# A graph network kernel on eight cores: another order of the contraction blocks of the second layer

**Profile.** The page is one execution under the profiler, slowest core; times in us unless marked ns, Lnnn a source line. Parts: engine busy times, 40 slices in busy tenths (PEclk is TensorE's granted clock), DMA queues, the critical chain, the costliest instruction groups (busy, mean ns, idle before and its releaser), DMA issues.

```text
span 83.5 us, 1546 instructions; the slowest of 8 cores (82.6 to 83.5 us)
## 1 busy us (share of the span) xinstructions
PE 71.5 (86%) x560; PEld 55.4 (66%) x560; DVE 52.4 (63%) x153; ACT 29.2 (35%) x70; POOL 33.4 (40%) x57
## 2 busy tenths in 40 slices
PE   4979999148999999699999999998999999999000
PEld 3748788106678867468686868684688888899000
DVE  0030256996488995989979646363120399997970
ACT  6034755790012905655733333153240011211110
POOL 5000006799999999999969420200000000000000
PEclk9999999965579999999999999999999999999996
DMA  0999899987995000000000000000000000014303
GB/s 7 287 190 227 277 353 414 280 101 263 373 403 216 10 0 0 0 12 4 0 0 0 4 0 8 0 0 0 0 0 0 0 8 0 0 80 171 126 17 109
DMA packets 3031, 8.22 MB, mean 98 GB/s; under 512 B 336, under 2 KB 592, under 8 KB 3024
## 3 DMA queue, kind: packets, MB, share of 16 engines
q1 hardware_dynamic: 3024, 8.13, 31.2%
HBM read 7.08 MB, written 1.05 MB: 97 GB/s over the span
## 4 chain that ended last, share of the span: by engine, by line
PE 39%; POOL 19%; DVE 17%; issue 14%; DMA 5%; ACT 2%; SPq 0%; POOLq 0%; DVEq 0%
POOL adj_h L189 6%; POOL y_h L185 5%; DMA xt_in<-xt 5%; PE agg_ps L276 4%; PE agg_ps L271 4%; PE uz_ps L329 4%; PE uz_ps L334 4%; DVE v L580 4%; PE uz_ps L330 4%; PE uz_ps L225 4%; DVE pre L585 3%; PE agg_ps L265 3%; POOL up L193 3%; DVE res L541 3%; PE agg_ps L293 3%
## 5 line engine op out<-in xcount | busy, mean ns | idle before, releaser
L430 ACT ACTIVATE std<-moments,eps 128x1 f32<-128x1 f32 x16 | 4.7, 294 | 30.9 <-DVE moments L529 30.9
L265 PE MATMUL agg_ps<-y_h,adj_h 128*128 128x257 f16 x64 | 9.8, 293 | 3.2 <-POOL adj_h L189 1.8
L507 DVE SCALAR_TENSOR_TENSOR adj_l<-adj_in,scale,adj_h 128x1024 f16<-128x1024 f32 x8 | 10.6, 1326 | 2.9 <-POOL adj_h L189 2.9
L294 PE MATMUL agg_ps<-z_l,adj_h 128*128 128x256 f16 x40 | 10.9, 273 | 0.0
L293 PE MATMUL agg_ps<-z_h,adj_h 128*128 128x256 f16 x40 | 10.9, 273 | 0.0
L295 PE MATMUL agg_ps<-z_h,adj_l 128*128 128x256 f16 x40 | 10.9, 273 | 0.0
L196 POOL TENSOR_SCALAR x_up<-x_in,up 128x256 f32<-128x256 f32 x8 | 9.8, 1229 | 1.3 <-POOL up L193 1.3
L189 POOL TENSOR_SCALAR adj_h<-adj_in,scale 128x1024 f16<-128x1024 f32 x8 | 8.9, 1114 | 1.3 <-DVE scale L493 1.3
L276 PE MATMUL agg_ps<-y_h,adj_l 128*128 128x257 f16 x64 | 9.3, 292 | 0.0
L411 ACT ACTIVATE adj_l<-adj_in 128x1024 bf16<-128x1024 f32 x8 | 8.4, 1049 | 2.5 <-DMA adj_in<-adjt 2.3
L271 PE MATMUL agg_ps<-y_l,adj_h 128*128 128x256 f16 x64 | 9.2, 291 | 0.0
(11 more groups left out here) (105 smaller groups left out, 142.5 us busy)
## 6 DMA issues: line engine op xcount, KB each, us to landing
adj_in<-adjt SPq DMA_DIRECT2D x8, 512.0 KB, 13.2
xt_in<-xt SPq DMA_DIRECT2D x4, 256.0 KB, 5.4
x_in<-x SPq DMA_DIRECT2D x2, 256.0 KB, 11.3
w_in<-w SPq DMA_DIRECT2D x1, 512.0 KB, 11.0
x_in<-x SPq DMA_DIRECT2D x1, 512.0 KB, 17.2
out<-res SPq DMA_DIRECT2D x1, 512.0 KB, 3.0
k_in<-k SPq DMA_DIRECT2D x1, 256.0 KB, 3.7
out<-res SPq DMA_DIRECT2D x1, 256.0 KB, 2.4
```

What stands on the lines that cost most here:

```text
L265: nc.tensor.matmul(agg_ps[i % 3][:, 0:F + 1], adj_block(adj_h, i, k), y_h[:, k, 0:F + 1], start=(k == 0), stop=False)
L294: nc.tensor.matmul(bank[:, 0:F], adj_block(adj_h, i, k), z_l[:, k], start=False, stop=False)
L507: nc.vector.scalar_tensor_tensor(adj_l[:, i], adj_in[:, i], col(scale, OF_ADJ[i]), adj_h[:, i], ALU.mult, ALU.subtract).then_inc(adjl_read ...
```

**Starting point.**

| what | before |
|---|---|
| median time (two runs, 84.92 and 86.44) | 85.68 us |
| the profiled execution's own time | 85.24 us |
| its span on the slowest core (8 cores: 82.6 to 83.5) | 83.5 us |
| PE (TensorE matmul) busy | 71.5 us, 86% |
| DVE (VectorE) busy | 52.4 us, 63% |
| ACT (ScalarE) busy | 29.2 us, 35% |
| POOL (GpSimd) busy | 33.4 us, 40% |

**Computes.**

```python
def L0(x, a, kernel):
    out = relu((a @ x) @ kernel)
    return out * (any(x != 0, axis=-1))

def L1(x, adj, W):                       # W: 256 x 512
    agg = (adj @ x) / maximum(sum(adj, -1), 1e-6)
    return relu(concat([x, agg], -1) @ W.T)

x = layernorm(x + L0(x, adj, L0_gnn_kernel))
x = layernorm(x + L1(x, adj, L1_gnn_W))
```

**Modification.** TensorE's order of second-layer work after the transpose of tile 7. `aggregate1(i, first, end)` multiplies blocks `first` to `end - 1` of tile `i`, with 8 blocks when none are given. The same matmuls are issued in both orders.

```diff
             transpose_x1(T - 1)
-            aggregate1(0, 5, 7)
-            aggregate1(1, 5, 7)
+            aggregate1(0, 5, 6)
+            aggregate1(1, 5, 6)
+            aggregate1(2, 0, 2)
             project_uz(T - 1)
-            aggregate1(2, 0, 7)
-            aggregate1(3, 0, 7)
-            for i in range(LATE):
-                aggregate1(i, T - 1, T)
+            aggregate1(0, 6, 7)
+            aggregate1(1, 6, 7)
+            aggregate1(2, 2, 6)
+            aggregate1(0, T - 1, T)
+            aggregate1(1, T - 1, T)
+            aggregate1(2, 6, T)
+            aggregate1(3)
             for i in range(LATE, T - 1):
                 aggregate1(i)
             aggregate1_last()
```

**Estimate beforehand.** VectorE was taken to bound the kernel before, TensorE's last matmul after, so the unchanged tail starts 2.0 us earlier. Taken off the time before, this gave 83.7 us, with a range of 83.0 to 84.5.

**After the run.** New time over old: 0.9767, so faster.

The changed kernel takes 83.07 us (median of 11 runs, 82.67 to 85.56) against 85.03 us (median of 10 runs, 84.89 to 86.58) for the kernel before: a ratio of 0.9767, 95% interval [0.9744, 0.9789], or 1.96 us less. The profiled execution took 83.33 us, its span is 81.5 us on the slowest core (8 cores: 80.1 to 81.5), 2.0 us less than before. TensorE is busy for 87% of the span, VectorE for 64%; these shares have hardly moved from 86% and 63% and tell nothing of the gain.

The account below looks back on a forecast made before the run.

Parts of the forecast that it names:

- VectorE stood idle for 4.18 us: Second layer before the change: VectorE waits 4.18 us for tile 0, then works almost without pause for 12.98 us.
- TensorE's last matmul would decide: End of the second layer: last matmul starts at 76.51, last half taken at 76.88, later than VectorE's 75.71.
- The filled pause: TensorE's pause before 58.40, ahead of the last projection: other blocks fill it, moving all later TensorE work 0.55 us forward.
- The start of tile 0: Second layer: tile 0's last matmul starts near 62.31 and VectorE takes it at 62.73, 3.18 us earlier than before.
- the last projection would wait for `x1t_l`: Milder risk at the last projection, forecast to start near 58.83: it waits for its operand after all, costing a few tenths.
- VectorE fall behind at tiles 5 and 6: Milder risk in the second layer: VectorE falls behind at these two tiles, costing a few tenths.
- The strongest worry: TensorE, without a pause from 57.5 on, is granted 1.2 GHz for some 4 us, costing 2 us, leaving 85.7 us.
- the distance from the start of the last matmul to the VectorE instruction that reads it: At the last half of tile 7: about 0.37 us from the last matmul's start to its reader.
- its 2.0 us: End of the kernel: the tail starts 2.0 us earlier, 78.89 less 76.88, and itself stays as it was.
- the slack of VectorE: At the last half: VectorE working nonstop could be there at 75.71, while TensorE lets it be taken at 76.88.

**Why the prediction was right, and where a size was off.**

In this part a tile is 128 rows of the result, and its aggregation adds up 8 blocks; block `k` needs `z` of tile `k`, which VectorE and ScalarE take from a projection by TensorE. TensorE finishes a tile's blocks, and VectorE then works on the tile. "The last half" is the second half of tile 7, the last that VectorE takes.

**The main cause: VectorE got its first finished tile 3.19 us earlier.** In the kernel before, the first four tiles of the second layer were all held back until `z` of tile 7 was there and then completed one after another, so VectorE stood idle for 4.18 us and then worked almost without a gap (one pause of 0.36 us, for ScalarE) up to the last half, 1.83 us behind the start of TensorE's last matmul. The prediction said this, and that after the change TensorE's last matmul would decide. Both hold. Moving block 7 of tiles 0 and 1 forward, with TensorE's pause left as it was, brought the last half 1.49 us earlier and timed at a ratio of 0.983, interval [0.979, 0.987]. The whole change brought 2.05 us there and a ratio of 0.9767.

**The filled pause is the smaller part.** Before the change TensorE paused at block 6 of tile 0 until `z` of tile 6 was there; the new order puts other blocks into that time. The prediction put this at 0.55 us. With the fill alone (block 7 of the first four tiles left where it was) the last half came 0.56 us earlier, although VectorE still set the end there: the pause lay ahead of tile 0's last block, so filling it moved VectorE's start too. The two parts add up, 1.49 plus 0.56 us, to the 2.05 us by which the whole change moved the last half.

**The bottleneck passed to TensorE.** With 8 matmuls (0.87 us) of tile 4 left out, the kernel before took its last half at the same moment, and the changed kernel 0.87 us earlier. With tile 0's completion put back by 0.66 us in the changed kernel, VectorE's wait at tile 5 went from 0.84 to 0.18 us and the last half did not move. So of the 3.19 us that VectorE gained at its start only 2.05 reached the end; the rest is now waiting for TensorE.

**The start of tile 0.** The prediction had VectorE at 62.73 us, 5.43 us after tile 7's transpose; the trace shows 5.42 to 5.43 on all cores. Its worry that the last projection would wait for `x1t_l`, the operand that VectorE prepares for it, did not come true: the projection starts 0.16 us behind the end of `x1t_l` (59.02 against 58.45 plus 0.41). This is a narrow margin. Nor did VectorE fall behind at tiles 5 and 6, another of its worries: at tile 5 it waited 0.83 us for TensorE. The strongest worry, a lower granted clock on a TensorE without pauses, did not show either: the granted clock is 1.00 (2.4 GHz) in each stretch of 5 us from 50 to 75 us, as before.

**Sizes that were off.** First, the distance from the start of the last matmul to the VectorE instruction that reads it: the prediction took 0.37 us for a tile of 128 columns, the trace has 0.34; at 256 columns it is 0.42 (62.91 less 62.49), as in the kernel before. The profile gives these matmuls 0.22 and 0.27 us, so 0.12 and 0.15 us more pass before VectorE starts. This agrees with the Trainium skill, Perfetto Trace Analysis, section "Per-instruction lifecycle", by which a matmul's end in the profile is an estimate and the acknowledgement of the write and the semaphore's way to the reader lie outside the window shown.

Second, the absolute time. The prediction subtracted its 2.0 us from the median of two runs, 84.92 and 86.44 us, so from 85.68 us, and came to 83.7 us. With ten runs the kernel before stands at 85.03 us, and the changed one at 83.07 us: the difference was right (1.96 us), the base was 0.65 us too high, because 86.44 is one of only two of the ten runs above 85.3 us. The time fell 0.07 us above the lower end of the range, 83.0; that it fell inside at all is in part luck.

Third, the slack of VectorE was taken in one sum: it could have been at the last half at 75.71 us, against TensorE's 76.88, so 1.17 us. The sum is about right, since VectorE takes 14.12 us from tile 0 to the last half (77.03 less 62.91) instead of 12.98. But most of it is spent at tile 5, in the wait of 0.83 us, and only some 0.2 us is left at the last half, where the distance from the start of `last_stats` (the statistics of the half before) to the last half grew from 0.19 to 0.41 us. Slack in the middle of a chain can't be used at its end: from tile 5 to the last half VectorE needed 5.09 us before the change (78.89 less 73.80) and has 5.30 now (77.03 less 71.73), so by this estimate less TensorE work behind tile 5 alone would bring some 0.2 us before VectorE set the end again. No run tried that.

**How the profile's shares could mislead.** TensorE was 86% busy and VectorE 63%, and the engine with the smaller share set the end. The Trainium skill, Perfetto Trace Analysis, section "Optimization Strategy", says that the most contended engine can change between regimes of a kernel, and that the gaps and their releasers are to be read within the regime in question. This case agrees: before the change VectorE, at 63% over the span, was busy for all 5.00 us from 70 to 75, in which it set the end. After it VectorE was busy for 3.73 us of that stretch; 0.83 us of the rest is the wait for TensorE at tile 5, and 0.36 us is the pause for ScalarE, which lay just behind 75 us before. TensorE was busy for the full 5.00 us both times, so busy shares alone did not tell the engine that set the end, even within this stretch; VectorE's lag behind the last matmul, 1.83 us before and 0.34 after, did.

**What to carry to other kernels.**

When a producer feeds a consumer tile by tile, and the consumer ends behind the producer, count the consumer's work back from its last piece: it must start that much earlier, and the cheapest way may be to finish the first tiles first rather than to bring all tiles on evenly. The gain ends where the producer's own last instruction plus the way to the reader becomes the later one; take the later of the two as the new end, and not the shift of the start. To see which engine sets the end, leave out a little of one engine's work: it moved the end by nothing before this change and in full after it.

**What the runs showed that was not expected.**

From the last transpose of the second layer (tile 7's) to the last normalization the cores agree within 0.03 us wherever the granted clock was 1.00, and so do traces of the same order from two chips. The cores reach that transpose 1.4 us apart in the trace after the change (56.06 to 57.49 us), and up to 3.2 us apart in another (55.91 to 59.07). What sets the slowest core apart thus arises, at that clock, mainly ahead of that transpose. For a late change of 0.5 us, distances inside the trace are the sharper measure. What makes a core late was not tried.
